# A second set of PSUM banks for the attention scores, used by alternate query tiles

## The chip, the cores and the metric

The kernel runs on the 8 cores of one Trainium2 chip. Each core computes two of the sixteen sequences by itself, with the same program; there is no exchange between cores. A time is the device time in microseconds (us) of the slowest core. TensorE is the matmul engine, VectorE (DVE in the profile), ScalarE (ACT) and GpSimd (POOL) the others, and SyncE (SP) only issues transfers.

## What is computed

One layer of attention and a quantised feed-forward block, each with its layer norms, on x of 16 x 2048 x 1024 in float32. The part that matters here:

```python
scaling = DIM ** (-0.5)                       # DIM = 1024, S = 2048
qkv = jnp.einsum('bsd,ed->bse', x, w_qkv)
q, k, v = jnp.split(qkv, 3, axis=-1)
att = jax.nn.softmax(jnp.einsum('bqd,bkd->bqk', q, k) * scaling, axis=-1)
y = jnp.einsum('bqk,bvd->bqd', att, v)
y = jnp.einsum('bqd,ed->bqe', y, w_fc) + b_fc
h = x + y
...                                           # layer norm of h
x = _layernorm(x + attention)                 # x1 of the kernel
x = _layernorm(x + ffn(x))                    # ffn: w1, convolution over time, silu, w2
```

The second einsum has no index in common between att and v along the keys: it sums each row of att and all rows of v separately. The kernel therefore needs of the softmax only the sum of each row, and multiplies it by one precomputed row (wrowbc). It still computes all scores, their row maxima and the exponentials.

## The kernel before

The program is a sequence of blocks; at the end of each all engines meet. Inside a block every engine has its own list of instructions and waits on counting semaphores: `mm` is raised by TensorE, `vv` by VectorE, `ssm` by ScalarE, and dX, dXb, dO, dOb, dG by transfers. The order of each list is written out by hand; nothing reorders it.

The stages of a core are: the weight statistics (W0); then for each of the two sequences a block of projections (queries, keys, and the row that replaces the values) and the block A3; then the first weight matrix is quantised (W1), F1 (first feed-forward matmul, convolution, silu, quantisation) runs over 16 slices of 256 positions, the second matrix is quantised, and F2 (second feed-forward matmul and last layer norm) runs over 32 tiles of 128 positions.

A3 is where the change lies. It loops over 16 tiles of 128 queries (qt). The scores of one tile against all 2048 keys fill four PSUM banks of 128 x 512 float32, `ps_s[0]` to `ps_s[3]` (kb = 0 to 3); a core's PSUM tensors are these four and `ps_a` to `ps_d`, one bank each. In the projections `ps_a` and `ps_b` take the results in turn (lines 453, 461 and 475), `ps_c` and `ps_d` the row sums (lines 500 and 536). In A3 the latter four are not used. For one qt:

- SyncE loads the 128 rows of x into xres (line 584), from qt = 2 on once the epilogue of tile qt-2 has used its half.
- TensorE waits until the exponentials of the tile before have read `ps_s` (lines 587 and 588), then issues 4 x 8 matmuls (line 592).
- VectorE waits for the last of them, takes four negated row maxima (line 601), and the least of these (line 604).
- ScalarE takes four exponentials with their row sums (line 610); the last one raises `ssm`, and its value is kept as exp_ev[qt].
- VectorE and ScalarE do the epilogue of the tile before, qt-1 (emit_epilogue, lines 291 to 398): bias, residual, two layer norms, the quantisation of the result, three stores.
- VectorE waits for exp_ev[qt] and makes the attention row of this tile from the sums (lines 623 to 630).

At qt = 0 there is no epilogue; the last one stands behind the loop. During A3 of the first sequence GpSimd's queue loads the input and the query weights of the second one (lines 433 and 411).

```python
                    if qt > 0:
                        p.wait("tensor", ssm, exp_ev[qt - 1])
                    for kb in range(KB):
                        for dc in range(DC):
```

Of the kernel before, what the change touches and what calls it, by code (L numbers as in the profile page):

```python
# [10 lines left out]
AF = mybir.ActivationFunctionType  # L11
# [70 lines left out]
def build_program(cfg: Cfg, debug=False):  # L82
    nc = bass.Bass("TRN2", target_bir_lowering=False)
    S, D, H, DC, HC = cfg.S, cfg.D, cfg.H, cfg.DC, cfg.HC
    T, G, KB, KBW = cfg.T, cfg.G, cfg.KB, cfg.KBW
# [68 lines left out]
    colsb = sb("colsb", (128, 48), F32)  # L154
    wbuf = sb("wbuf", (128, DC * D), BF16)

    ps_s = [E(nc.psum_tensor(f"ps_s{i}", [128, 512], F32)) for i in range(4)]
    ps_a = E(nc.psum_tensor("ps_a", [128, 512], F32))
    ps_b = E(nc.psum_tensor("ps_b", [128, 512], F32))
    ps_c = E(nc.psum_tensor("ps_c", [128, 512], F32))  # L160
    ps_d = E(nc.psum_tensor("ps_d", [128, 512], F32))
# [10 lines left out]
    ssm = Sem(E(nc.semaphore("ssm")))  # L172
    gg = Sem(E(nc.semaphore("gg")))

    p = PB(nc, "P0")
    for dst, srcd in ((ident, ident_d), (identf, identf_d), (esel, esel_d),
                      (onescol, ones_d), (c128, c128_d)):
        p.op("sync", lambda s, dst=dst, srcd=srcd: s.dma_start(
            out=dst[:], in_=srcd.ap()), inc=dS, k=16)
    p.op("sync", lambda s: s.dma_start(  # L180
        out=gammaBC[:], in_=_ap(gamma_d.tensor, 0, [[0, 128], [1, D]])),
        inc=dS, k=16)
    p.op("sync", lambda s: s.dma_start(
        out=betaBC[:], in_=_ap(beta_d.tensor, 0, [[0, 128], [1, D]])),
        inc=dS, k=16)
    p.op("sync", lambda s: s.dma_start(
        out=bfcBC[:], in_=_ap(bfc_d.tensor, 0, [[0, 128], [1, D]])),
        inc=dS, k=16)
    for c in range(HC):
        p.op("sync", lambda s, c=c: s.dma_start(  # L190
            out=cwcol[:, 3 * c:3 * c + 3], in_=cw_d[c * 128:(c + 1) * 128, :]),
            inc=dS, k=16)
    for c in range(HC):
        p.op("sync", lambda s, c=c: s.dma_start(
            out=cbcol[:, c:c + 1], in_=cb_d[c * 128:(c + 1) * 128, :]),
# [6 lines left out]
    with nc.sbuf_tensor("wstage", [128, H], F32) as wstage, \  # L202
         nc.sbuf_tensor("wstage2", [128, H], F32) as wstage2, \
         nc.sbuf_tensor("wabs", [128, H], F32) as wabs:
        p = PB(nc, "W0")
# [5 lines left out]
        for i, (src, width) in enumerate(chunks):  # L211
# [7 lines left out]
            if i >= 1:  # L219
                p.wait("scalar", vv, vv.n)  # L220
            p.op("scalar", lambda sc, stage=stage, width=width: sc.activation(
                out=wabs[:, 0:width], in_=stage[:, 0:width], func=AF.Abs), inc=ssm)
            p.wait("vector", ssm, ssm.n)
            p.op("vector", lambda v, i=i, width=width: v.reduce_sum(
                out=colsb[:, i:i + 1], in_=wabs[:, 0:width], axis=AX.X), inc=vv)
        p.op("vector", lambda v: v.reduce_sum(
            out=cols[:, 0:1], in_=colsb[:, 0:DC], axis=AX.X))
        p.op("vector", lambda v: v.reduce_sum(
            out=cols[:, 1:2], in_=colsb[:, DC:DC + HC], axis=AX.X), inc=vv)
# [8 lines left out]
            out=wsmat[0:1, 2:3], in0=wsmat[0:1, 0:1], scalar1=1.0 / (D * H),  # L238
            scalar2=1e-5, op0=ALU.mult, op1=ALU.max))
        p.op("vector", lambda v: v.tensor_scalar(  # L240
            out=wsmat[0:1, 3:4], in0=wsmat[0:1, 1:2], scalar1=1.0 / (D * H),
# [6 lines left out]
            out=wsmat[0:1, 8:9], in0=wsmat[0:1, 6:7], scalar1=-1.0, scalar2=None,  # L248
            op0=ALU.mult))
        p.op("vector", lambda v: v.tensor_scalar(  # L250
            out=wsmat[0:1, 9:10], in0=wsmat[0:1, 7:8], scalar1=-1.0, scalar2=None,
# [187 lines left out]
    for s_i in range(NSEQ):  # L439
        if True:  # L440
            p = PB(nc, f"APRO_{s_i}")
# [39 lines left out]
            for dc in range(DC):  # L481
                p.op("vector", lambda v, dc=dc: v.reduce_sum(
                    out=colsb[:, 32 + dc:33 + dc], in_=xf[:, dc * S:(dc + 1) * S],
# [5 lines left out]
            for dc in range(DC):  # L489
                sem = dS if dc % 2 == 0 else dSb  # L490
                if dc >= 2:
# [3 lines left out]
                    out=wf32[:, (dc % 2) * D:(dc % 2 + 1) * D],  # L495
                    in_=wvT[dc * 128:(dc + 1) * 128, :]), inc=sem, k=16)
# [8 lines left out]
            for h in range(NDH):  # L505
                bank = ps_c if h == 0 else ps_d
                p.op("vector", lambda v, h=h, bank=bank: v.tensor_copy(
                    out=vrow[0:1, h * DH:(h + 1) * DH], in_=bank[0:1, 0:DH]),
# [5 lines left out]
            for dc in range(DC):  # L514
                p.op("sync", lambda s, dc=dc: s.dma_start(
                    out=colsb[:, 40 + dc:41 + dc],
                    in_=_ap(vrow_d.tensor, dc * 128, [[1, 128], [1, 1]])),
# [7 lines left out]
        for dc in range(DC):  # L525
            sem = dS if dc % 2 == 0 else dSb
            if dc >= 2:
# [3 lines left out]
                out=wf32[:, (dc % 2) * D:(dc % 2 + 1) * D],  # L531
                in_=wfcT[dc * 128:(dc + 1) * 128, :]), inc=sem, k=16)
# [7 lines left out]
        for h in range(NDH):  # L540
# [3 lines left out]
                out=rowbuf[0:1, 0:DH], in_=bank[0:1, 0:DH]), inc=vv)  # L544
# [7 lines left out]
                out=wrowbc[:, h * DH:(h + 1) * DH], in_=ps_s[0][:, 0:DH]),  # L552
# [5 lines left out]
        disc = Ea(nc.sbuf_tensor(f"disc{s_i}", [128, KBW], F32))  # L558
# [10 lines left out]
        if True:  # L569
            if True:  # L570
                p = PB(nc, f"A3_{s_i}")
                if s_i + 1 < NSEQ:
                    emit_A0(p, s_i + 1)
                dO_bases = {0: dO.n, 1: dOb.n}
                exp_ev = {}
                mm_at = {}
                epi_q = {}
                for qt in range(NGRP * NQT):
                    row0 = s_i * S + qt * 128
                    qcol = qt * 128  # L580
                    ldsem = dX if qt % 2 == 0 else dXb
                    if qt >= 2:
                        p.wait("sync", vv, ev_h2_list[qt - 2])
                    p.op("sync", lambda s, row0=row0, qt=qt: s.dma_start(
                        out=xres[:, (qt % 2) * D:(qt % 2 + 1) * D],
                        in_=x_tm[row0:row0 + 128, :]), inc=ldsem, k=16)
                    if qt > 0:
                        p.wait("tensor", ssm, exp_ev[qt - 1])
                    for kb in range(KB):
                        for dc in range(DC):  # L590
                            p.op("tensor", lambda t, qcol=qcol, kb=kb, dc=dc:
                                 t.matmul(  # L592
                                     ps_s[kb][:, 0:KBW],
                                     qf[:, dc * S + qcol: dc * S + qcol + 128],
                                     kf[:, dc * S + kb * KBW: dc * S + (kb + 1) * KBW],
                                     start=(dc == 0), stop=(dc == DC - 1)),
                                 inc=(mm if kb == KB - 1 and dc == DC - 1 else None))
                    mm_at[qt] = mm.n
                    p.wait("vector", mm, mm.n)
                    for kb in range(KB):  # L600
                        p.op("vector", lambda v, kb=kb: v.reduce_max(
                            out=colsb[:, kb:kb + 1], in_=ps_s[kb][:, 0:KBW],
                            axis=AX.X, negate=True))
                    p.op("vector", lambda v: v.tensor_reduce(  # L604
                        out=colsb[:, 8:9], in_=colsb[:, 0:KB], axis=AX.X,
                        op=ALU.min), inc=vv)
                    ev_negm = vv.n
                    p.wait("scalar", vv, ev_negm)
                    for kb in range(KB):
                        p.op("scalar", lambda sc, kb=kb: sc.activation(  # L610
                            out=disc[:], in_=ps_s[kb][:, 0:KBW], func=AF.Exp,
                            bias=colsb[:, 8:9], scale=1.0,
                            accum_out=colsb[:, 16 + kb:17 + kb]),
                            inc=(ssm if kb == KB - 1 else None))
                    exp_ev[qt] = ssm.n
                    if qt >= 1:
                        row0p, parp, stop, depp, ldp = epi_q[qt - 1]
                        ev = emit_epilogue(p, row0p, None, None, mm_at[qt - 1],
                                           eb, "attn", parp, dep_store=depp,
                                           sto=stop, ldsem=ldp)  # L620
                        ev_h2_list.append(ev)
                    p.wait("vector", ssm, exp_ev[qt])
                    p.op("vector", lambda v: v.reduce_sum(
                        out=colsb[:, 24:25], in_=colsb[:, 16:16 + KB], axis=AX.X))
                    p.op("vector", lambda v: v.reciprocal(
                        out=colsb[:, 25:26], in_=colsb[:, 24:25]))
                    p.op("vector", lambda v: v.tensor_scalar(
                        out=colsb[:, 26:27], in0=colsb[:, 24:25],
                        scalar1=colsb[:, 25:26], scalar2=None, op0=ALU.mult))
                    p.op("vector", lambda v: v.tensor_scalar(  # L630
                        out=atile[:], in0=wrowbc[:], scalar1=colsb[:, 26:27],
                        scalar2=None, op0=ALU.mult), inc=vv)
                    par = qt % 2
                    sto = dO if par == 0 else dOb
                    dep = dO_bases[par] + (48 * (qt // 2) if qt >= 2 else 0)
                    if qt == 0:
                        ev_h2_list = []
                    epi_q[qt] = (row0, par, sto, dep, ldsem)
                qt_last = NGRP * NQT - 1
                row0p, parp, stop, depp, ldp = epi_q[qt_last]  # L640
                ev = emit_epilogue(p, row0p, None, None, mm_at[qt_last], eb,
                                   "attn", parp, dep_store=depp, sto=stop,
                                   ldsem=ldp)
                ev_h2_list.append(ev)
                p.run()
        p = PB(nc, f"A3drain_{s_i}")
# [52 lines left out]
    with nc.sbuf_tensor("xqF", [128, 2 * DC * WW], BF16) as xqF, \  # L699
# [12 lines left out]
        p = PB(nc, "F1")  # L712
# [129 lines left out]
        for i in range(NT1):  # L842
# [9 lines left out]
                     out=f1bc[:, fb_s + off:fb_s + off + W],  # L852
# [5 lines left out]
            for hp in range(HC // 2):  # L858
# [26 lines left out]
                for hc in (hc0, hc0 + 1):  # L885
# [3 lines left out]
                        out=ubuf[:, hc * T1W2 + off: hc * T1W2 + off + W],  # L889
# [11 lines left out]
                for hc in (hc0, hc0 + 1):  # L901
                    p.wait("scalar", vv, ev_u[(i, hc)])
                    p.op("scalar", lambda sc, hc=hc: sc.activation(  # L903
                        out=vt1[:, (hc % 4) * T1W2:(hc % 4) * T1W2 + T1],
                        in_=ubuf[:, hc * T1W2 + 1:hc * T1W2 + 1 + T1],
                        func=AF.Identity,
# [7 lines left out]
            if i + 2 < NT1:  # L914
# [3 lines left out]
                out=maxM[:, 0:T1],  # L918
# [253 lines left out]
```

How the kernel before makes its waits and increments, by code:

```python
        def cl(e, fn=fn, tgt=tgt, drain=drain):  # L52
            ins = fn(e)
            if tgt is not None:
                ins.then_inc(*tgt)
            if drain:
                e.drain()
# [3 lines left out]
    def wait(self, eng, sem, val):  # L61
        self.items[eng].append(lambda e, h=sem.h, v=val: e.wait_ge(h, v))
```

## Time and profile before

| | us |
|---|---|
| median of 2 runs | 4836.69 |
| the two runs | 4819.26, 4854.13 |
| the profiled execution | 4822.61 |
| its span (slowest core, 1) | 4821.1 |
| spans of the 8 cores | 4809.6 to 4821.1 |

The span runs from the first to the last instruction of the slowest core; the time of the execution includes what lies around it, 1.5 us. The profile is of that one execution. Its page gives busy times by engine and by group of instructions (source line, engine, operation, output tile <- input tiles), with the mean duration of one and the idle time of the engine just before them, put down to whatever ended it. PE is TensorE's matmuls, PEld its weight loads. PEclk is the granted clock of TensorE as a share of the full 2.4 GHz.

### The profile page before, as it was taken

The page shows a single profiled execution, that of the slowest core. Times are in us where ns is not written, and L with a number is a line of the kernel's source. Part 1 is how long each engine was busy: PE and PEld are TensorE (multiplying, and loading weights), DVE is VectorE, ACT ScalarE, POOL GpSimd, SP SyncE. Part 2 cuts the span into 40 slices and gives each one's busy share as a digit, 9 for nine tenths or more (in the row PEclk, how much of TensorE's full clock was granted, in tenths as well). Part 3 has the DMA queues.
Part 4 walks back from the last instruction along what each step waited for, and adds up shares of the span by engine and source line. Part 5 has one row for each costly group of instructions (what it writes and reads, how often), then busy time and mean ns, then how long its engine had stood idle before and what let it go on. Part 6 is the DMA issues. An engine that isn't in the chain of part 4 may idle for free. (4 is left out here: it accounts for less than half of the span.)

```text
span 4821.1 us, 34747 instructions; the slowest of 8 cores (4809.6 to 4821.1 us)
## 1 busy us (share of the span) xinstructions
PE 1782.9 (37%) x8500; PEld 935.9 (19%) x8500; DVE 3281.8 (68%) x4522; ACT 970.7 (20%) x1773; POOL 25.7 (1%) x52
## 2 busy tenths in 40 slices
PE   0046433246433104333222232223333233107999
PEld 0022111022111002222111121112222122003444
DVE  3313488833588767888888888888888888873334
ACT  2200122200122103222222222223222232100111
POOL 0000000000000000000000000000000000000000
PEclk9998767678767557656666666657556666558999
DMA  5521531111111140000000000000000000045443
GB/s 164 160 37 37 100 62 50 44 33 48 53 46 48 42 151 7 24 24 1 24 24 24 24 1 24 24 24 16 9 24 24 24 15 4 18 136 170 157 144 110
DMA packets 189262, 258.93 MB, mean 54 GB/s; under 512 B 63490, under 2 KB 131330, under 8 KB 187012
## 3 DMA queue, kind: packets, MB, share of 16 engines
q1 hardware_dynamic: 163716, 197.95, 13.7%
q0 software_dynamic: 6912, 16.78, 2.7%
q10 hardware_dynamic: 18432, 41.97, 2.3%
q14 instruction: 132, 1.08, 0.1%
q8 instruction: 70, 1.15, 0.1%
HBM read 188.47 MB, written 75.52 MB: 55 GB/s over the span
## 5 line engine op out<-in xcount | busy, mean ns | idle before, releaser
L872 PE MATMUL ps_a<-xqF,tw 128*128 128x258 bf16 (+1 forms) x1024 | 207.2, 370 | 1077.6 <-DVE ubuf L888 849.5
L592 PE MATMUL ps_s<-kf,qf 128*128 128x512 bf16 x1024 | 284.9, 447 | 513.6 <-ACT disc L610 511.2
L774 ACT ACTIVATE ubuf<-vt 128x256 f32<-128x256 f32 x512 | 214.5, 419 | 1101.8 <-DVE vt L766 1085.7
L872 PEld LDWEIGHTS ps_a<-xqF,tw 128*128 128x128 bf16 x1024 | 120.0, 125 | 1152.7 <-issue 1114.7
L819 DVE TENSOR_TENSOR accb<-accb,rbuf 128x2048 bf16<-128x2048 bf16 x256 | 313.6, 1225 | 19.4 <-issue 0.4
L903 ACT ACTIVATE vt<-ubuf,cbcol,cwcol 128x256 f32<-128x256 f32 x512 | 309.0, 604 | 81.7 <-DVE ubuf L888 36.4
L872 PE MATMUL ps_s<-xqF,tw 128*128 128x258 bf16 (+1 forms) x2048 | 304.9, 311 | 40.4 <-DVE ubuf L888 39.7
L759 DVE SCALAR_TENSOR_TENSOR vt<-ubuf,cwcol,vt 128x256 f32<-128x256 f32 x512 | 248.4, 485 | 88.8 <-issue 68.9
L766 DVE SCALAR_TENSOR_TENSOR vt<-ubuf,cwcol,vt 128x256 f32<-128x256 f32 x512 | 248.2, 485 | 40.4 <-issue 2.6
L1040 PE MATMUL ps_c<-tw,hq 128*128 128x512 bf16 x512 | 194.9, 381 | 206.7 <-DMA hq<-hqs 206.7
L917 DVE TENSOR_REDUCE maxM<-ubuf 128x256 f32<-128x8192 f32 x16 | 247.5, 15468 | 9.9 <-ACT ubuf L774 9.9
L797 ACT ACTIVATE iqq<-zscr,c 128x2048 int32<-128x2048 f32 x64 | 128.3, 2004 | 589.1 <-DVE zscr L786 589.1
L872 PEld LDWEIGHTS ps_s<-xqF,tw 128*128 128x128 bf16 x2048 | 219.9, 111 | 132.1 <-issue 77.6
L592 PEld LDWEIGHTS ps_s<-kf,qf 128*128 128x128 bf16 x1024 | 111.8, 111 | 687.3 <-issue 608.1
L924 PE MATMUL ps_c<-identf,maxM 128*128 128x128 f32 x64 | 19.1, 454 | 607.7 <-DVE maxM L917 607.7
L872 PE MATMUL ps_b<-xqF,tw 128*128 128x258 bf16 (+1 forms) x1024 | 217.6, 383 | 0.0
L453 PE MATMUL ps_a<-xfb,wbuf 128*128 128x512 bf16 x512 | 127.3, 394 | 218.6 <-DMA wbuf<-wqT 81.7
L1049 PE MATMUL ps_d<-tw,hq 128*128 128x512 bf16 x512 | 194.8, 380 | 0.0
L1040 PE MATMUL ps_s<-tw,hq 128*128 128x512 bf16 x512 | 194.0, 379 | 0.0
L1049 PE MATMUL ps_s<-tw,hq 128*128 128x512 bf16 x512 | 194.0, 379 | 0.0
L816 DVE TENSOR_SCALAR rbuf<-dsb 128x2048 bf16<-128x2048 bf16 x256 | 177.7, 694 | 20.3 <-issue 0.9
L610 ACT ACTIVATE disc<-ps_s,colsb 128x512 f32<-128x512 f32 x128 | 88.2, 689 | 407.7 <-DVE colsb L604 401.1
(137 smaller groups left out, 3050.0 us busy)
## 6 DMA issues: line engine op xcount, KB each, us to landing
hqs<-hqst SPq DMA_DIRECT2D x16, 2048.0 KB, 8.8
wstage<-w1T SPq DMA_DIRECT2D x8, 2048.0 KB, 10.1
wstage<-w2T SPq DMA_DIRECT2D x32, 512.0 KB, 4.0
xres<-x_tm SPq DMA_DIRECT2D x32, 512.0 KB, 3.5
x1s<-x1t ACTq DMA_DIRECT2D x32, 512.0 KB, 10.2
qstage<-w1T SPq DMA_DIRECT2D x8, 2048.0 KB, 9.6
qstage<-w2T SPq DMA_DIRECT2D x32, 512.0 KB, 3.7
xres<-x1s SPq DMA_DIRECT2D x32, 512.0 KB, 7.7
```

What stands on the lines that cost most here:

```text
L592: t.matmul(ps_s[kb][:, 0:KBW], qf[:, dc * S + qcol: dc * S + qcol + 128], kf[:, dc * S + kb * KBW: dc * S + (kb + 1) * KBW], start=(dc == ...
L759: v.scalar_tensor_tensor(out=vt2[:, cpar * T1W2:cpar * T1W2 + T1], in0=ubuf[:, hc * T1W2:hc * T1W2 + T1], scalar=cwcol[:, 3 * hc:3 * hc + ...
L766: v.scalar_tensor_tensor(out=vt1[:, cq * T1W2:cq * T1W2 + T1], in0=ubuf[:, hc * T1W2 + 2:hc * T1W2 + 2 + T1], scalar=cwcol[:, 3 * hc + 2:3 ...
L774: p.op("scalar", lambda sc, hc=hc, cq=cq: sc.activation(out=ubuf[:, hc * T1W2 + 1:hc * T1W2 + 1 + T1], in_=vt1[:, cq * T1W2:cq * T1W2 + T1 ...
L797: p.op("scalar", lambda sc, FD=FD: sc.activation(out=iqq[:, 0:FD], in_=zscr[:, 0:FD], func=AF.Identity, bias=c128[:, 0:1], scale=1.0), inc ...
L816: p.op("vector", lambda v, FD=FD, thr=thr: v.tensor_scalar(out=rbuf[:, 0:FD], in0=dsb[:, 0:FD], scalar1=thr, scalar2=None, op0=ALU.is_ge))
L819: p.op("vector", lambda v, FD=FD: v.tensor_tensor(out=accb[:, 0:FD], in0=accb[:, 0:FD], in1=rbuf[:, 0:FD], op=ALU.add))
L872: par=par, lo=lo, hi=hi, w0=w0, W=W: t.matmul(bank[:, 0:W], tw[:, dc * H + hc * 128: dc * H + hc * 128 + 128], xqF[:, (par * DC + dc) * WW ...
L903: p.op("scalar", lambda sc, hc=hc: sc.activation(out=vt1[:, (hc % 4) * T1W2:(hc % 4) * T1W2 + T1], in_=ubuf[:, hc * T1W2 + 1:hc * T1W2 + 1 ...
L917: p.op("vector", lambda v: v.reduce_max(out=maxM[:, 0:T1], in_=_ap(ubuf, 1, [[HC * T1W2, 128], [1, T1], [T1W2, HC]]), axis=AX.X, apply_abs ...
L1040: banks=banks: t.matmul(banks[0][:, 0:DH], hq2[:, slot + hc * T1 + sq * 128: slot + hc * T1 + sq * 128 + 128], tw[:, hc * D + 0:hc * D + D ...
L1049: banks=banks: t.matmul(banks[1][:, 0:DH], hq2[:, slot + hc * T1 + sq * 128: slot + hc * T1 + sq * 128 + 128], tw[:, hc * D + DH:hc * D + ...
```

## The change

Odd tiles put their scores into `ps_a` to `ps_d`, even tiles into `ps_s[0]` to `ps_s[3]` as before. TensorE waits, from the third tile on, for the exponentials of the tile before the last, which is the one that used the same banks. The maxima and the exponentials read the banks of their tile. Nothing else differs.

```diff
+                    pset = ((ps_s[0], ps_s[1], ps_s[2], ps_s[3])
+                            if qt % 2 == 0 else (ps_a, ps_b, ps_c, ps_d))
-                    if qt > 0:
-                        p.wait("tensor", ssm, exp_ev[qt - 1])
+                    if qt > 1:
+                        p.wait("tensor", ssm, exp_ev[qt - 2])
...
-                                     ps_s[kb][:, 0:KBW],
+                                     pset[kb][:, 0:KBW],
...
-                            out=colsb[:, kb:kb + 1], in_=ps_s[kb][:, 0:KBW],
+                            out=colsb[:, kb:kb + 1], in_=pset[kb][:, 0:KBW],
...
-                            out=disc[:], in_=ps_s[kb][:, 0:KBW], func=AF.Exp,
+                            out=disc[:], in_=pset[kb][:, 0:KBW], func=AF.Exp,
```

## Rows read from the trace of the kernel before

**Rows 1.** The page: span, busy time of each engine (share of the span), instructions.
```profile
span 4821.1 us, 34747 instructions; the slowest of 8 cores (4809.6 to 4821.1 us)
...
PE 1782.9 (37%) x8500; PEld 935.9 (19%) x8500; DVE 3281.8 (68%) x4522; ACT 970.7 (20%) x1773; POOL 25.7 (1%) x52
```

**Rows 2.** Busy time by stretch: A3 of the first sequence, and F2.
```profile
core 1: us, PE busy (x) PEld busy (x) DVE busy (x) ACT busy (x) POOL busy (x), PEclk, DMA share, GB/s
523.00:978.00 455.00, 143.25 (x512) 55.96 (x512) 351.12 (x572) 101.20 (x257) 8.53 (x16) 0.67 0.28 60
...
4440.00:4821.00 381.00, 371.06 (x1720) 168.01 (x1717) 150.82 (x250) 43.69 (x112) 0.00 (x0) 0.99 0.41 136
```

**Rows 3.** The page's groups: busy, mean ns | idle before, releaser and its share.
```profile
L592 PE MATMUL ps_s<-kf,qf 128*128 128x512 bf16 x1024 | 284.9, 447 | 513.6 <-ACT disc L610 511.2
```

**Rows 4.** VectorE's waits, 523 to 1678 us: total us, times, longest.
```profile
DVE colsb L601 <- PE ps_s L592: 31.4, 4, 9.3
...
DVE colsb L623 <- ACT disc L610: 9.7, 2, 4.8
...
DVE colsb L601 <- issue: 4.9, 28, 0.5
```

**Rows 5.** Timeline of TensorE: start, us; tiles 0, 1, 3; second sequence's tile 0.
```profile
523.19 8.75 PE L592 MATMUL ps_s<-kf,qf 128*128 128x512 bf16 x32 [1.19 <-PEq L65]
540.14 8.96 PE L592 MATMUL ps_s<-kf,qf 128*128 128x512 bf16 x32 [8.20 <-ACT disc L610]
...
583.71 9.35 PE L592 MATMUL ps_s<-kf,qf 128*128 128x512 bf16 x32 [18.15 <-ACT disc L610]
...
1222.32 7.07 PE L592 MATMUL ps_s<-kf,qf 128*128 128x512 bf16 x32 [1.18 <-PEq L65]
```

**Rows 6.** Timeline of VectorE in the steady loop, before the maxima of tile 3.
```profile
603.34 0.75 DVE L630 TENSOR_SCALAR atile<-wrowbc,colsb 128x1024 f32<-128x1024 f32 x1
604.61 2.99 DVE L601 TENSOR_REDUCE colsb<-ps_s 128x1 f32<-128x512 f32 x4 [0.52 <-issue]
```

**Rows 7.** Timeline of VectorE before the maxima of tile 1, both sequences.
```profile
540.87 0.75 DVE L630 TENSOR_SCALAR atile<-wrowbc,colsb 128x1024 f32<-128x1024 f32 x1
...
549.21 2.99 DVE L601 TENSOR_REDUCE colsb<-ps_s 128x1 f32<-128x512 f32 x4 [7.58 <-PE ps_s L592]
...
1246.09 2.99 DVE L601 TENSOR_REDUCE colsb<-ps_s 128x1 f32<-128x512 f32 x4 [7.03 <-PE ps_s L592]
```

**Rows 8.** VectorE's PSUM reads by line: ns min/median/max, first and last start.
```profile
L461 DVE TENSOR_SCALAR qf<-ps_a x32: 691/692/692, 293.4 to 1047.0; 128x512 bf16<-128x512 f32 x32
...
L601 DVE TENSOR_REDUCE colsb<-ps_s x128: 691/692/693, 532.1 to 1632.9; 128x1 f32<-128x512 f32 x128
```

**Rows 9.** Timeline of TensorE: matmuls of a projection; weight loads of tile 0.
```profile
300.88 1.89 PE L453 MATMUL ps_b<-xfb,wbuf 128*128 128x512 bf16 x8
...
345.77 1.89 PE L453 MATMUL ps_b<-xfb,wbuf 128*128 128x512 bf16 x8
...
524.14 0.15 PEld L592 LDWEIGHTS ps_s<-kf,qf 128*128 128x128 bf16 x1 [0.28 <-issue]
...
524.57 0.15 PEld L592 LDWEIGHTS ps_s<-kf,qf 128*128 128x128 bf16 x1 [0.27 <-issue]
```

**Rows 10.** The two loads of xres issued at 523 us, until they land.
```profile
DMA to landing us min/median/max: 3.8/4.3/4.8
```

**Rows 11.** Timeline of ScalarE: the last exponential of tile 1 and its read-out.
```profile
555.09 0.69 ACT L610 ACTIVATE disc<-ps_s,colsb 128x512 f32<-128x512 f32 x1
...
555.67 0.19 ACT L610 ACTIVATION_READ_ACCUMULATOR disc<-ps_s,colsb 128x1 f32 x1
```

**Rows 12.** F2: waits from 4440 us on, and two neighbouring matmuls.
```profile
DVE htile L280 <- PE ps_s L1049: 97.4, 14, 7.0
...
4499.67 0.38 PE L1040 MATMUL ps_s<-tw,hq 128*128 128x512 bf16 x1
4499.88 0.38 PE L1049 MATMUL ps_s<-tw,hq 128*128 128x512 bf16 x1
```

More of the change, by code:

```diff
@@ L586, in build_program @@
                         in_=x_tm[row0:row0 + 128, :]), inc=ldsem, k=16)
-                    if qt > 0:
-                        p.wait("tensor", ssm, exp_ev[qt - 1])
+                    pset = ((ps_s[0], ps_s[1], ps_s[2], ps_s[3])
+                            if qt % 2 == 0 else (ps_a, ps_b, ps_c, ps_d))
+                    if qt > 1:
+                        p.wait("tensor", ssm, exp_ev[qt - 2])
                     for kb in range(KB):
                         for dc in range(DC):
-                            p.op("tensor", lambda t, qcol=qcol, kb=kb, dc=dc:
-                                 t.matmul(
-                                     ps_s[kb][:, 0:KBW],
+                            p.op("tensor", lambda t, qcol=qcol, kb=kb, dc=dc,
+                                 pset=pset: t.matmul(
+                                     pset[kb][:, 0:KBW],
                                      qf[:, dc * S + qcol: dc * S + qcol + 128],
@@ L600, in build_program @@
                     for kb in range(KB):
-                        p.op("vector", lambda v, kb=kb: v.reduce_max(
-                            out=colsb[:, kb:kb + 1], in_=ps_s[kb][:, 0:KBW],
+                        p.op("vector", lambda v, kb=kb, pset=pset: v.reduce_max(
+                            out=colsb[:, kb:kb + 1], in_=pset[kb][:, 0:KBW],
                             axis=AX.X, negate=True))
@@ L609, in build_program @@
                     for kb in range(KB):
-                        p.op("scalar", lambda sc, kb=kb: sc.activation(
-                            out=disc[:], in_=ps_s[kb][:, 0:KBW], func=AF.Exp,
+                        p.op("scalar", lambda sc, kb=kb, pset=pset: sc.activation(
+                            out=disc[:], in_=pset[kb][:, 0:KBW], func=AF.Exp,
                             bias=colsb[:, 8:9], scale=1.0,
```

## Prediction

> **What bounds the kernel now.** I read the profile from the outside in. The engine shares come first [rows 1]: VectorE is busy 68% of the 4821.1 us span, TensorE 37%, so on average VectorE sets the pace. An average hides stages, so the next view is the table by stretches [rows 2]. The change touches only stage A3, the score and softmax loop, which runs once for each of a core's two sequences (523 to 978 and 1222 to 1678 us). In the first of them TensorE is busy 143 of 455 us and VectorE 351. The last stage, F2, is the other way round: TensorE is busy 371 of 381 us at a granted clock of 0.99.
>
> The page gives a tempting number [rows 3]: before the score matmuls TensorE idles 511.2 us, all of it released by the exponentials of line 610. That is the wait which the change loosens. Idle time matters only if somebody waits for the late result. The consumer is the row maximum of line 601 on VectorE, and the table of who waited for whom answers it [rows 4]: over both A3 stages VectorE waited for the scores 4 times, 31.4 us together; at the other 28 of 32 tiles it waited for nothing but its own issue, at most 0.5 us. The reader is to see here that 511.2 us of idle TensorE and 31.4 us of path are two views of one wait.
>
> The timeline says why. In the steady loop TensorE starts tile 3 at 583.71 and is done 9.35 us later, at 593.06 [rows 5]; VectorE asks for those scores at 604.61, straight after line 630 of the tile before [rows 6]. The scores have then been ready for 11.5 us. In between VectorE had the whole epilogue of an earlier tile to do. A tile takes it 27.7 us: line 601 starts at 549.21 for tile 1 [rows 7] and at 604.61 for tile 3. The four real waits are tiles 0 and 1 of each sequence [rows 7]. At tile 0 nothing can be done in advance: the query and key projections have just ended (9.3 and, as the remainder of the 31.4, 7.5 us). At tile 1 there is no epilogue yet that could cover the matmuls: VectorE ends line 630 at 540.87 + 0.75 = 541.62 and stands idle 7.58 us until 549.21; in the second sequence 7.03 us. Those two are what the change can reach.
>
> **The change part by part.**
>
> *The second set of banks* (ps_a to ps_d for odd tiles) costs nothing in itself. The matmuls, maxima and exponentials are the same in number, shape and type. Does the bank matter to the reader? VectorE reads ps_a and ps_b in the projections, with matmuls running into the neighbouring bank, at 692 ns, and line 601 reads ps_s at 692 ns too [rows 8]. No term.
>
> *The wait moves from exp_ev[qt-1] to exp_ev[qt-2].* In the steady loop TensorE computes tile qt+2 in the slot where it computed tile qt+1: it still starts as the exponentials of tile qt end. Same phase, same neighbours, one tile further ahead. Slack grows from 11.5 us to 11.5 + 27.7 = 39, and more of what is already there is worth nothing: 0 us for tiles 2 to 15. One wait fewer per sequence is within TensorE's idle time: 0 us.
>
> *Tile 1 of each sequence* gains. It now has no wait, so its matmuls follow those of tile 0, which end at 523.19 + 8.75 = 531.94 [rows 5]. How long do they take? After an idle stretch of 8.20 us they took 8.96 us. With no break in front I take 7 us, what tile 0 of the second sequence took (7.07); 32 matmuls at the pitch of the projection would be 6.9 (26 groups of 8 from 300.88 to 345.77, so 1.727 us for 8 and 0.216 for one [rows 9]). Scores are ready at 538.9 to 540.9, both ahead of 541.62, so the choice does not touch the sum. VectorE then goes on after its usual 0.16 us instead of 7.58 and 7.03:
> first sequence 7.58 - 0.16 = 7.42 us; second 7.03 - 0.16 = 6.87 us; **sum 14.3 us.**
> The bound from below: if tile 1 ran wholly at the lower of TensorE's two levels, where weight loads stand 0.43 us apart [rows 9], 32 matmuls are 13.8 us, ready at 545.7 and 1243.2; that leaves 3.4 and 2.8, together 6.2 us. I take 14.3, because in those 45 us without a break the pitch does not fall back.
>
> *What is late next.* Everything on VectorE and ScalarE from tile 1 on shifts forward by 7 us. The epilogue of tile 0 starts at about 545.2 and reads xres; that load is issued as the stage begins and lands within 3.8 to 4.8 us [rows 10]. Tile 2's matmuls wait for the exponentials of tile 0, whose end (540.14, where tile 1 starts now) does not move; at 9 us or so they are done by 550 and wanted at 549.21 + 27.7 - 7.4 = 569.5. Tile 3 waits for the exponentials of tile 1, near 548.5, and is wanted 27.7 us after tile 2. No new wait appears. The 4.83 us in which VectorE waits for the exponentials of tile 0 [rows 4] stays, twice, untouched.
>
> *ScalarE beside running matmuls.* Before, no score matmul runs while line 610 reads PSUM; now those of tiles 1 and 2 do, during the exponentials of tiles 0 and 1. No row shows ScalarE reading PSUM beside a matmul. At best it costs 0, as VectorE's reads beside the projection's matmuls do. At worst I let it double: 4 exponentials of 0.69 + 0.19 us [rows 11] cost 3.5 us more per tile, and I count both tiles as on the path in full. Two tiles, two sequences: 4 x 3.5 = 14 us, the gain eaten. I take 0, the nearest row being VectorE's [rows 8]. A speed-up has no cause, since the instructions are the same.
>
> *The rest.* The stage ends in VectorE's last epilogue and its stores, then all engines meet; TensorE being done earlier does not let the next projection start sooner. F1 and F2 have no edit.
>
> The profiled execution took 4822.61 us, with a span of 4821.1. Minus 14.3: **4808 us**. The median shown, 4836.69, is of two runs 35 us apart, 4819.26 and 4854.13; the profiled one lies with the lower. Against the median the gain would read as 0.6%, of which only 0.3% is the change.
>
> A rule that speaks for more: the Trainium skill, Perfetto Trace Analysis, section Optimization Strategy, says that the same gap repeating on the engine that should be saturated can mean that there is too little SBUF or PSUM for the next tile. TensorE's 18 us gap before each tile looks like that. The condition is what decides: the saturated engine here is VectorE, and its row before line 601 shows no such gap [rows 4]. By that rule read on TensorE's gap the change would be worth the matmuls of every tile (priced as the second rival); read on VectorE's it is worth the 14.3.
>
> **The rivals.**
>
> 1. *Nothing is gained* (4809 to 4823): ScalarE's reads or a cold tile 1 eat the fill's gain, as bounded above, or tile 1 is held by something the trace of before cannot show, such as TensorE's instructions not being there. Against it: tile 0 starts from the same straight code without such a hold. At the full price the time is 4822.6.
>
> 2. *Much is gained*: the wait for the exponentials paces the loop after all, and taking it away removes a tile's matmuls from the path, about 9.1 us at 28 steady tiles, 255 us, with the fill's 14.3 a time of 4553. This is also what the Trainium skill's page Perfetto Trace Analysis would suggest in its section Matmuls, where it has matmul groups rotate through different banks so that the evacuation overlaps. For it: the 511.2 us. Against it: 28 tiles with at most 0.5 us before line 601, and 11.5 us of measured slack.
>
> 3. *Slower*: the matmuls of F2 lose clock. F2 is the one stage that TensorE sets: 2048 matmuls at a pitch of 0.216 us, with VectorE waiting for them again and again [rows 12]. At the lower level a matmul takes 0.43 us, 0.214 more. If the denser burst at the start of A3 changed the clock granted later, the loss begins to outweigh the gain at 14.3 / 0.214 = 67 matmuls, and passes 2% (97 us) at about 520, a quarter of F2; that case would read some 4920 us. Against it: the new burst, tiles 0 to 3 almost without a break, is some 33 us, and the projection's 45 us leave F2 at 0.99 now; F2 also begins thousands of microseconds after the last burst.
>
> **How the numbers follow.** The forecast (a gain of 12 to 15 us) gets 0.87, rival 1 0.10, rival 2 0.01, rival 3 0.02. The predicted time is the forecast's own, 4808. For the range I add what single runs do without any change: 3 us below the profiled execution and 31.5 above it. Below: 4808 less 3, and a further 5 because the time is that of the slowest core and its place among eight may shift, 4800. Above: the other run's 4854.13 less 14.3 is 4840, which also takes in all of rival 1. A measurement of this kernel can tell about 2% from no change, 97 us; forecast and rival 1 both lie inside it. Faster by over 2%: 0.01. Within 2%: 0.97. Slower by over 2%: 0.02.
>
> **What would show the steps right or wrong.** In the profile after: (a) the second block of score matmuls follows the first with no idle time, and takes about 7 us; (b) the waits for line 592 before line 601 number 2 instead of 4, with some 17 us; (c) each A3 stage is about 7 us shorter, and the steady tile is unchanged at 27.7 us or a little less; (d) TensorE's idle time released by the exponentials stays near 500 us, only one tile further ahead; (e) line 610 keeps 0.69 us. The prediction is wrong if the steady tile changes length, if line 610 lengthens in tiles 0 and 1, or if F2's granted clock leaves 0.99.

## The result, and the profile after

| | before | after |
|---|---|---|
| median, us | 4840.09 (37 runs) | 4812.78 (38 runs) |
| ratio, 95% interval | | 0.9954, [0.9934, 0.9973] |
| profiled execution, us | 4822.61 | 4801.07 |
| its span, us | 4821.1 | 4799.5 |

4808 was forecast, within 4800 to 4840 and within 2% of before. The interval of the ratio stands for a gain of 13 to 32 us; the forecast's 14.3 lies in it, at its low end.
The page of the changed kernel, span and busy times, to be held against [rows 1]:

```profile
span 4799.5 us, 34745 instructions; the slowest of 8 cores (4785.7 to 4799.5 us)
...
PE 1777.1 (37%) x8500; PEld 936.0 (20%) x8500; DVE 3281.7 (68%) x4522; ACT 967.6 (20%) x1773; POOL 25.8 (1%) x52
```

The busy times are the same to within 6 us; the two instructions fewer are the two waits. Line numbers from 587 on are two higher now. The timeline of TensorE at the start of A3, as in [rows 5]: start, us, what, and the idle time before it in brackets. Odd tiles show as four groups, one per bank.

```profile
523.33 8.75 PE L594 MATMUL ps_s<-kf,qf 128*128 128x512 bf16 x32 [1.19 <-PEq L65]
531.92 1.89 PE L594 MATMUL ps_a<-kf,qf 128*128 128x512 bf16 x8
...
537.10 1.89 PE L594 MATMUL ps_d<-kf,qf 128*128 128x512 bf16 x8
540.28 7.07 PE L594 MATMUL ps_s<-kf,qf 128*128 128x512 bf16 x32 [1.29 <-ACT disc L612]
548.72 1.89 PE L594 MATMUL ps_a<-kf,qf 128*128 128x512 bf16 x8 [1.37 <-ACT disc L612]
...
576.41 9.53 PE L594 MATMUL ps_s<-kf,qf 128*128 128x512 bf16 x32 [20.63 <-ACT disc L612]
```

Tile 1 follows tile 0 without a break and is done at 538.99. Tiles 2 and 3 start as the exponentials of tiles 0 and 1 end. From tile 4 on, at 576.41, the loop is in its old phase, one tile ahead. VectorE at the same place, against [rows 7]:

```profile
541.00 0.75 DVE L632 TENSOR_SCALAR atile<-wrowbc,colsb 128x1024 f32<-128x1024 f32 x1
541.92 0.69 DVE L603 TENSOR_REDUCE colsb<-ps_a 128x1 f32<-128x512 f32 x1 [0.16 <-issue]
```

0.16 us where 7.58 stood. VectorE's waits over both A3 stages, against [rows 4]:

```profile
DVE colsb L603 <- PE ps_s L594: 18.1, 2, 9.3
...
DVE colsb L625 <- ACT disc L612: 9.6, 2, 4.8
...
DVE colsb L603 <- issue: 5.3, 30, 0.5
```

Two waits for scores are left of four, 18.1 us of 31.4. ScalarE's reads of PSUM beside running matmuls, which no row of before showed, by line with ns min/median/max:

```profile
L612 ACT ACTIVATE disc<-ps_s,colsb x64: 687/687/689, 536.8 to 1598.0; 128x512 f32<-128x512 f32 x64
...
L612 ACT ACTIVATE disc<-ps_a,colsb x16: 687/687/688, 545.2 to 1622.8; 128x512 f32<-128x512 f32 x16
```

None of them is longer than 689 ns, those of tiles 0 and 1 included.

The stretch that the change edits can be read far more sharply than the whole time. I take the length of A3 in a sequence, from the start of the first score matmul to the start of the row of tile 15 (line 630, now 632), on each core, and give the median of the eight. Before: 436.4 us in both sequences. After: 429.1 and 428.6. **The gain in A3 is 7.3 + 7.8 = 15.1 us**, against a forecast of 7.4 + 6.9. The profiled span fell by 21.6; the other 6.5 us lie in stretches without an edit, in those two executions (from the end of A3 to the end of F1, for instance, 2432.0 us before and 2429.2 after, mean of the cores).

### The profile page after: what moved, and what is told of

Its sections match the earlier page's. It is cut to its first block and busy times, and to the rows that moved or that the text cites. A ratio compares the mean times of both kernels' runs of the same rounds, so it can differ in the third digit from the quotient of the medians.

```text
span 4799.5 us, 34745 instructions; the slowest of 8 cores (4785.7 to 4799.5 us)
## 1 busy us (share of the span) xinstructions
PE 1777.1 (37%) x8500; PEld 936.0 (20%) x8500; DVE 3281.7 (68%) x4522; ACT 967.6 (20%) x1773; POOL 25.8 (1%) x52
## 5 line engine op out<-in xcount | busy, mean ns | idle before, releaser
L594 PE MATMUL ps_s<-kf,qf 128*128 128x512 bf16 x512 | 141.4, 445 | 228.4 <-ACT disc L612 226.1
L224 DVE TENSOR_REDUCE colsb<-wabs 128x1 f32<-128x1024 f32 (+1 forms) x40 | 74.4, 1860 | 128.0 <-ACT wabs L221 128.0
L811 DVE SCALAR_TENSOR_TENSOR dsb<-zscr,iqq 128x2048 bf16<-128x2048 f32 x64 | 146.7, 2293 | 20.2 <-ACT iqq L799 9.0
```

Of the source, the lines that this page charges most:

```text
L594: pset=pset: t.matmul(pset[kb][:, 0:KBW], qf[:, dc * S + qcol: dc * S + qcol + 128], kf[:, dc * S + kb * KBW: dc * S + (kb + 1) * KBW], st ...
L811: p.op("vector", lambda v, FD=FD: v.scalar_tensor_tensor(out=dsb[:, 0:FD], in0=zscr[:, 0:FD], scalar=128.0, in1=iqq[:, 0:FD], op0=ALU.add, ...
```

## The experiments

In the expectations, "cover theory" stands for the prediction's account: VectorE sets the pace of A3, and the epilogue that it does between two tiles covers the matmuls, so that only tile 1, which has no epilogue in front of it, can gain.

### Which part of the edit carries the gain

Three kernels take the edit apart. *The banks alone*, with the old wait:

```diff
-                    if qt > 1:
-                        p.wait("tensor", ssm, exp_ev[qt - 2])
+                    if qt > 0:
+                        p.wait("tensor", ssm, exp_ev[qt - 1])
```

> Odd tiles use the second banks, but TensorE still waits for the exponentials of the tile before (exp_ev[qt-1]). Cover theory: banks cost nothing and give nothing, so the time is that of the kernel before, within 3 us in the trace; VectorE again waits 4 times for the scores, some 31 us; ratio to before 1.000. Rival (the banks themselves matter, for instance because VectorE or ScalarE read them faster): the exponentials differ from 689 ns or the maxima from 692 ns, and part of the gain of the full change appears.

*Tile 1 alone* is let go early, the loop waits as before:

```diff
-                        p.wait("tensor", ssm, exp_ev[qt - 2])
+                        p.wait("tensor", ssm, exp_ev[qt - 1])
```

> Only tile 1 of each sequence is let go early; from tile 2 on TensorE waits for exp_ev[qt-1] as before. Cover theory: this holds the whole gain, 14.3 us (7.4 + 6.9), although TensorE is never two tiles ahead in the loop; two waits of VectorE for scores remain, some 17 to 18 us; ratio about 0.997. Rival (the steady loop gains too, which the measured 0.9954 of the full change leaves room for): this version reads at least 8 us slower than the full change in the length of the two A3 stages.

*All but tile 1*:

```diff
-                    if qt > 1:
-                        p.wait("tensor", ssm, exp_ev[qt - 2])
+                    if qt > 0:
+                        p.wait("tensor", ssm, exp_ev[max(qt - 2, 0)])
```

> The complement: tile 1 waits for the exponentials of tile 0 as before, all later tiles wait only for the tile before the last. Cover theory: no gain, ratio 1.000, four waits of VectorE for scores with some 31 us, the steady tile at 27.3 to 27.7 us. Rival (the loop's wait matters): a gain of 8 us or more; if the wait paced the loop in full, 255 us.

| kernel | ratio to before, 95% interval | A3, first and second sequence, us |
|---|---|---|
| before | | 436.4, 436.4 |
| banks alone | 1.0001 [0.9967, 1.0034] | 435.6, 436.6 |
| all but tile 1 | 0.9991 [0.9972, 1.0010] | 436.1, 436.6 |
| tile 1 alone | 0.9976 [0.9954, 0.9997] | 429.4, 429.3 |
| the full change | 0.9954 [0.9934, 0.9973] | 429.1, 428.6 |

The ratios alone do not part the full change from tile 1 alone, since their intervals overlap; the stage lengths do, with one profiled execution of eight cores for each kernel. A single row of the trace shows it as well: line 632 runs once a tile, and its first and last start in the first sequence, on the slowest core, are 15 tiles apart. In this order, the banks alone, tile 1 alone, all but tile 1, and the full change (for before it is 540.9 to 960.2, 419.3 us):

```profile
L632 DVE TENSOR_SCALAR atile<-wrowbc,colsb x16: 752/753/754, 550.1 to 969.8; 128x1024 f32<-128x1024 f32 x16
```
```profile
L632 DVE TENSOR_SCALAR atile<-wrowbc,colsb x16: 752/753/755, 565.2 to 976.7; 128x1024 f32<-128x1024 f32 x16
```
```profile
L632 DVE TENSOR_SCALAR atile<-wrowbc,colsb x16: 752/753/753, 547.2 to 967.2; 128x1024 f32<-128x1024 f32 x16
```
```profile
L632 DVE TENSOR_SCALAR atile<-wrowbc,colsb x16: 752/753/755, 541.0 to 952.7; 128x1024 f32<-128x1024 f32 x16
```

That is 419.7, 411.5, 420.0 and 411.7 us. The kernel with all but tile 1 is the most instructive, for TensorE does run ahead in it. Its timeline:

```profile
546.44 3.57 PE L594 MATMUL ps_a<-kf,qf 128*128 128x512 bf16 x8 [8.19 <-ACT disc L612]
...
554.57 1.89 PE L594 MATMUL ps_d<-kf,qf 128*128 128x512 bf16 x8
556.29 7.07 PE L594 MATMUL ps_s<-kf,qf 128*128 128x512 bf16 x32
563.36 1.89 PE L594 MATMUL ps_a<-kf,qf 128*128 128x512 bf16 x8
```

Tiles 2 and 3 follow tile 1 without a break, and VectorE has not gained a microsecond by it. The rival that the loop's wait matters, which the ratio of 0.9954 had left room for, falls: tile 1 alone and the full change differ by 0.3 and 0.7 us.

### Is it slack that makes the loop's wait worthless?

If so, longer matmuls must bring the wait to life in the kernel before, and the second set of banks must then be worth something in the loop. Both kernels compute the scores of each tile three times over:

```diff
-                    for kb in range(KB):
+                    for rp, kb in [(r_, k_) for r_ in range(3) for k_ in range(KB)]:
...
-                                 inc=(mm if kb == KB - 1 and dc == DC - 1 else None))
+                                 inc=(mm if rp == 2 and kb == KB - 1 and dc == DC - 1 else None))
```

> The kernel before with the scores of each tile computed three times over (96 matmuls instead of 32, the result is the same). A tile's matmuls then take 9.3 + 13.8 = some 23 us, 11.5 us of which beyond the slack found in the trace is not hidden. Cover theory: the loop runs at 6.8 us (maxima to the end of the exponentials) + 23.2 = 30.0 us a tile instead of 27.6, 14 tiles in two sequences, about 68 us, and tiles 0 and 1 add 13.8 us each, 55 us: some 123 us over the kernel before, and VectorE waits for scores before all 32 tiles. Rival (TensorE paces already): each tile grows by the full 13.8 us, 32 times, 440 us.

> The changed kernel with each tile's scores computed three times over. Cover theory: 21 to 23 us of matmuls per tile fit into VectorE's 27.6 once TensorE may be a tile ahead, so the loop stays at 27.3 to 27.7 us; tile 0 adds 13.8 us and tile 1 is waited for some 11 us, together 49 us over the changed kernel, about 35 us over the kernel before, and 88 us below the tripled kernel before. Rival 1 (the second banks do not let TensorE run ahead): as the tripled kernel before.

Measured, in one run of each: 4982.35 us for the tripled kernel before and 4863.52 for the tripled changed one, beside 4836.01 for the kernel before on the same chip. A3: 508.1 and 509.4 us against 453.0 and 454.3. First the tripled kernel before, TensorE and VectorE's waits for it, then VectorE of the tripled changed kernel at two tiles that follow one another:

```profile
620.97 23.48 PE L592 MATMUL ps_s<-kf,qf 128*128 128x512 bf16 x96 [6.91 <-ACT disc L610]
651.70 23.48 PE L592 MATMUL ps_s<-kf,qf 128*128 128x512 bf16 x96 [7.25 <-ACT disc L610]
...
DVE colsb L601 <- PE ps_s L592: 182.2, 32, 23.2
```
```profile
735.23 0.75 DVE L632 TENSOR_SCALAR atile<-wrowbc,colsb 128x1024 f32<-128x1024 f32 x1
736.14 0.69 DVE L603 TENSOR_REDUCE colsb<-ps_a 128x1 f32<-128x512 f32 x1 [0.16 <-issue]
...
762.84 0.75 DVE L632 TENSOR_SCALAR atile<-wrowbc,colsb 128x1024 f32<-128x1024 f32 x1
763.76 2.99 DVE L603 TENSOR_REDUCE colsb<-ps_s 128x1 f32<-128x512 f32 x4 [0.16 <-issue]
```

With one set of banks the loop is paced by the chain of TensorE, maxima and exponentials (30.7 us a tile, and VectorE waits for the scores before all 32 tiles, as expected); with two sets the same matmuls vanish behind VectorE's 27.6. The tripled kernel before lost 144.7 us in A3 where 123 was expected: a block took 23.5 to 23.8 us instead of 23.2, the gap between two blocks 6.9 to 7.3 instead of 6.8, and the loop it is compared with 27.4 instead of 27.6, together some 0.8 us for each of 28 tiles. The changed one lost 49.6 in A3, as expected. So the banks do what they are made for, from the point on where the matmuls no longer fit into the slack. In the kernel as it is they fit.

### The cover taken away

The other way to use up the slack is to take VectorE's work away. The epilogue of A3 is cut to three operations: no bias, no layer norms, no rounding, so the result is another. The stores stay.

```diff
+        if kind != "ffn":
...
+            p.op("vector", lambda v: v.tensor_tensor(
+                out=x1, in0=atile[:], in1=xr, op=ALU.add), inc=vv)
...
+            p.op("vector", lambda v: v.tensor_scalar(
+                out=C(20), in0=x1[:, 0:1], scalar1=0.0, scalar2=0.03,
...
+            p.op("vector", lambda v: v.tensor_scalar(
+                out=xq, in0=x1, scalar1=16.0, scalar2=None, op0=ALU.mult),
```

> The kernel before with VectorE's epilogue in A3 cut to three operations (no layer norms, no rounding, so the result is another); the three stores stay. The cover is gone. Cover theory: each tile now runs like tile 1 did, 15.9 us from one block of matmuls to the next, VectorE waits for scores before every tile (some 7 us each), A3 is about 260 us a sequence instead of 457, and the time about 4430 us.

> The changed kernel with the same cut epilogue. Cover theory: with the cover gone the same change is worth 7 us at every tile: 8.5 us a tile (maxima 3.2, exponentials 3.7, the row 1.6), about 143 us a sequence, 234 us less than the light kernel before, about 4195 us (up to 60 us more if the stores pace it). Rival (the change is worth nothing in the loop whatever VectorE does): 14 us less than the light kernel before.

Then the same pair with the two large stores of each tile moved behind the loop, because the first pair showed a wait that hid the answer. Each of the four kernels ran once, the first pair on one chip and the second on another:

> The kernel before with the three-operation epilogue, and the two large stores of each tile taken out of the loop; as many of the same size are issued behind it instead (the result is another). Cover theory: unchanged against the light kernel with its stores in the loop, 15.9 to 16.4 us a tile, since TensorE, VectorE and ScalarE follow one another there: some 260 us from the first score matmul to the last row.

> The changed kernel with the same cut epilogue and the stores behind the loop. In the light changed kernel VectorE waited 231 us for stores. Cover theory: without them in the loop a tile takes 8.5 us (maxima 3.2, exponentials 3.7, the row 1.6), in the second sequence, where no loads for the next one run, 140 us from the first score matmul to the last row against some 260 of its partner. Rival (something else, such as the loads of xres or TensorE itself at 9 us a tile, paces): 145 to 190 us.

| | time, us | A3, us, before's banks | A3, us, two sets |
|---|---|---|---|
| stores in the loop | 4507.11, 4459.37 | 263.6, 260.1 | 246.4, 185.2 |
| stores behind it | 4542.62, 4430.77 | 261.4, 261.5 | 191.8, 166.9 |

VectorE's waits over both stages, light kernel before and light changed kernel with the stores in the loop:

```profile
DVE colsb L625 <- PE ps_s L616: 245.8, 31, 10.3
DVE x1t L281 <- DMA xqs<-xqt: 26.7, 10, 6.0
```
```profile
DVE x1t L281 <- DMA xqs<-xqt: 231.5, 27, 16.6
DVE colsb L627 <- PE ps_s L618: 17.2, 2, 9.6
```

The first pair shows half of the theory at once: without the cover VectorE waits for scores before 31 tiles, some 8 us each, at 16.3 us a tile where 15.9 was expected. The whole time missed by more, 4507.11 us against 4430: that figure took 197 us a sequence off, by an A3 of 457 us before, where the length measured here is 436.4. The second half missed outright: 4459.37 us against some 4195. The waits for scores do go down to 2, and 231.5 us of waits for the stores of the tile before the last stand in their place; 92 us were gained in A3 and not 234. (The instruction that waits also needs the load of its rows of x, which took 25.7 us to land in the median of this kernel and 6.7 in the changed one; the profile names the store as what came last.) With the stores out of the loop it is 69.6 + 94.6 = 164 us. The second sequence took 166.9 us where 140 was expected; that lies in the range of 145 to 190 us which the expectation gave to its rival, that something else paces. VectorE waits for a transfer even there, the store of 128 scale factors that stayed in the loop. The second sequence on the slowest core, with that wait and what is left of the one for scores:

```profile
DVE x1t L281 <- DMA f1s<-cols: 52.5, 11, 8.8
...
DVE colsb L620 <- PE ps_s L611: 7.6, 1, 7.6
```

TensorE's timeline on the same core has stretches in which tiles start 8.85 and 8.43 us apart:

```profile
1158.64 7.07 PE L611 MATMUL ps_s<-kf,qf 128*128 128x512 bf16 x32
1167.49 1.89 PE L611 MATMUL ps_a<-kf,qf 128*128 128x512 bf16 x8 [1.78 <-ACT disc L629]
...
1175.92 7.07 PE L611 MATMUL ps_s<-kf,qf 128*128 128x512 bf16 x32 [1.36 <-ACT disc L629]
```

That is the expected 8.5; on the median core the average is 10.0. So the loop's wait is worth several microseconds a tile once nothing covers it (16.3 against 10.0 us in the second sequence); the expected 8.5 us a tile throughout was not reached. Waits for transfers take at least a part of the rest; no run here has them all removed, so how much is open.

### If VectorE paces A3, then fewer or better placed operations are worth more

First two wide operations fewer per tile, on top of the change:

```diff
-                    p.op("vector", lambda v: v.tensor_scalar(
-                        out=atile[:], in0=wrowbc[:], scalar1=colsb[:, 26:27],
-                        scalar2=None, op0=ALU.mult), inc=vv)
+                    p.op("vector", lambda v: v.scalar_tensor_tensor(
+                        out=htile[:], in0=wrowbc[:], scalar=colsb[:, 26:27],
+                        in1=bfcBC[:], op0=ALU.mult, op1=ALU.add), inc=vv)
...
+            p.op("vector", lambda v: v.scalar_tensor_tensor(
+                out=ln1t[:], in0=atile[:], scalar=C(2), in1=gammaBC[:],
+                op0=ALU.subtract, op1=ALU.mult))
...
+        p.op("vector", lambda v: v.scalar_tensor_tensor(
+            out=htile[:], in0=ln1t[:], scalar=C(7), in1=betaBC[:],
+            op0=ALU.mult, op1=ALU.add))
```

> The full change, and in A3 VectorE does two wide operations fewer per tile: the bias is added in the instruction that scales wrowbc (removes one of 0.75 us), and gamma and beta are applied by two instructions with a column scalar in place of three (removes one of 0.81 us; the first of the two runs while ScalarE does the logarithm and exponential, which hides a wait of 0.7 us). Cover theory (VectorE paces A3): per tile 0.83 + 0.89 + 0.68 = 2.4 us less, 32 tiles, 77 us, so ratio to before 0.981 (91 us with the 14.3). Rival (ScalarE's or the transfers' part paces): under half of it.

The ratio is 0.9932 [0.9903, 0.9962] instead of 0.981, and a tile takes 26.72 us, only 0.72 less than in the changed kernel. This expectation fell, and its rival, under half of the 2.4 us because ScalarE's part paces, is what came. A line of VectorE's waits tells why, and ScalarE's timeline in one tile completes it:

```profile
DVE cols L300 <- ACT sqsc L296: 61.1, 30, 2.3
```
```profile
648.34 0.69 ACT L610 ACTIVATE disc<-ps_s,colsb 128x512 f32<-128x512 f32 x1 [13.92 <-DVE colsb L604]
...
651.79 1.06 ACT L296 ACTIVATE sqsc<-atile 128x1024 f32<-128x1024 f32 x1
```

(The number in front is the start; its exponentials begin at 648.34 and the square only at 651.79.) The square of the epilogue stands in ScalarE's queue behind the four exponentials of the next tile. Before, three wide VectorE operations lay beside those exponentials; with one of them gone VectorE just waits longer, 2.03 us a tile (22.3 us in all before, 61.1 now). That takes back 1.3 us of the 2.4. Another 0.2 goes because each of the three new instructions takes 1.284 us, where 1.226 had been counted. That leaves 0.9 against the 0.72 measured; the last 0.2 are not accounted for.

So the order was changed: the first part of a tile's epilogue, down to the logarithm and exponential of the second layer norm, is emitted straight behind its row and ahead of the next maxima.

```diff
                     epi_q[qt] = (row0, par, sto, dep, ldsem)
+                    sq_ev[qt] = emit_epilogue(p, row0, None, None, mm_at[qt],
+                                              eb, "attn", par, dep_store=dep,
+                                              sto=sto, ldsem=ldsem, half=1)
```

> The changed kernel, the two saved operations of the earlier run, and another order on VectorE and ScalarE: the first part of a tile's epilogue (residual, first layer norm, sums and logarithm and exponential of the second) is done straight behind its row, ahead of the next tile's maxima, so that ScalarE's squares are not queued behind the exponentials and the maxima cover its last two instructions. The earlier run left waits of 2.03 and 0.74 us per tile for ScalarE. Theory (VectorE paces, ScalarE's place in the order makes its waits): 26.72 - 2.03 - 0.74 = 23.95 us a tile against 27.94 before, some 125 us over 32 tiles, ratio 0.974. Rival (other waits take their place): a tile stays over 25.5 us.

> The same with one set of banks and the wait on exp_ev[qt-1], as before the change. Cover theory: the first part of tile 0's epilogue, some 9.5 us of VectorE, now lies between its row and the maxima of tile 1 and covers the 9 us of matmuls that nothing covered before; so the second set of banks is worth nothing here, within 3 us of the version with both sets in the length of A3. Rival: the 14 to 15 us of the change are additional, and this version is slower by them.

| kernel | ratio to before, 95% interval | A3, us |
|---|---|---|
| new order, two sets of banks | 0.9761 [0.9671, 0.9851] | 381.1, 383.0 |
| new order, one set | 0.9737 [0.9645, 0.9829] | 382.1, 383.1 |

Both beat the kernel before, though three and four runs leave the intervals wide, and by the length of A3 also the changed one: 24.35 us a tile instead of 27.44, expected 23.95. The waits for the squares are gone but for single ones. And the second set of banks is worth 1.1 us over both sequences together, nothing that can be told from zero, because what lies between the row of tile 0 and the maxima of tile 1 is now long enough to cover the matmuls. VectorE's waits with one set:

```profile
DVE colsb L607 <- PE ps_s L598: 16.8, 2, 9.2
DVE colsb L629 <- ACT disc L616: 9.6, 2, 4.8
```

## Why the prediction was right

- *VectorE sets A3 and the 511.2 us of idle TensorE are not on the path.* Held: the kernel with all but tile 1 lets TensorE run ahead in the loop and gains nothing, and TensorE's idle time is still 448.6 us after. I had put it near 500; the size was off because tile 3 starts with 1.37 us of idle time in front instead of 18.15 and tile 2 with 1.29 instead of 6.91, which cost nothing and gave nothing.
- *Banks: 0 us.* Held, in the kernel with the banks alone, to within 1 us of A3; the maxima take 690 to 693 ns there.
- *Tile 1: 7.42 + 6.87 us.* Measured 7.3 + 7.8 in A3, and 7.0 + 7.1 with tile 1 alone. The matmuls of tile 1 took 7.07 us, ready at 538.99 of the 541.62 allowed. The lower bound of 6.2, a tile 1 wholly at the lower clock, did not occur in the changed kernel's profile.
- *The steady tile.* I had read 27.7 us from tiles 1 to 3; over the whole loop it is 27.4 in both kernels. The sum does not use it.
- *Nothing else becomes late.* Held; no new wait in the list.
- *ScalarE beside matmuls: taken as 0, bounded by 14 us.* Measured as 0.
- *The whole time.* The forecast of 4808 is against the profiled execution; the median came to 4812.78, and the ratio's centre is 22 us, with 14.3 within its interval. That 4808 and 4812.78 lie so close is in part luck: the median of before is now 4840.09, and 14.3 less would be 4825.8. The trace puts 15 us into A3. Whether the rest is more than the scatter between executions is not settled; no experiment showed a place for it.
- *Rival 2* priced a wait that paces the loop at 255 us. With the cover taken away the same edit did gain 164 us in A3, so its mechanism exists; what made it wrong here is the 11.5 us of slack, which the tripled matmuls used up with the effect expected, if somewhat larger (144.7 us for 123). *Rival 3*: F2 kept its granted clock of 0.99, from 4440 us on.

## What to carry to other kernels

Before adding buffers, look for who waits on the late result, not for who is idle: a producer that idles 18 us a tile was worth nothing, and only the loop's first tiles, where no earlier work covers the hand-over, paid. A second buffer and an order that puts covering work into that gap buy the same microseconds; here the order made the buffers superfluous. And before an operation is taken off the pacing engine, look which other engine's work it ran beside: a removal is worth only what the next wait leaves of it.

## What had not been expected of the hardware

- A vector instruction with a column scalar and a second full operand took 1.284 us for 128 x 1024 float32 (lines 312, 332 and 630 of the kernel with fewer operations), where the one with two tensors and an immediate took 1.226 (line 388 in the same kernel). Folding a 0.75 us scaling into it thus costs 0.06 us.
- The small store of 128 values of 4 bytes took long to land: 13.3 us in the median in the kernel before, 17.4 in the second sequence of the light changed kernel with the large stores behind the loop. There it was the one VectorE waited for, while the stores of 512 KB behind the loop took 7.1 us. Why it takes so long is not shown.
